# An attention and feed-forward block on one Trainium2 core: the loop over head groups written out, and the gates and the second modulation moved later in the setup

## Chip, cores and metric

The kernel runs on 1 core of one Trainium2 chip. The metric is the device time of one execution in microseconds. The engines are TensorE (PE; its weight loads are PEld), VectorE (DVE), ScalarE (ACT), GpSimd (POOL) and SyncE (SP).

## The reference, cut to what matters

The input has 1024 tokens of width 256. A conditioning vector c gives six rows of 256 through one product. The attention has 20 heads with queries and keys from low-rank latents (96 and 64 wide).

```python
mod = (_silu(L0_c) @ L0_wmod).reshape(1, 6, 1, -1)
sa, ca, ga, sb, cb, gb = (mod[:, i] for i in range(6))
ga = (2 * (ga >= 0) - 1) * jnp.maximum(jnp.abs(ga), 0.25)      # gb likewise
h = _layernorm(x) * (1 + ca) + sa
x = x + ga * attention(h, w_q_a, w_q_b, w_kv_a, w_kv_b, w_o, g_q_a, g_kv_a)
h = _layernorm(x) * (1 + cb) + sb
x = x + gb * ffn(h, weight, bias)
```

The rows `sa`, `ca` (the first modulation) are needed at the very start. `ga` and `gb` (the gates) and `sb`, `cb` (the second modulation) are needed only from the output projection on.

## The kernel before

The program has a **setup**, five **head groups** of four heads, and an **end**.

The setup loads everything, normalises x, makes the latents, turns the weights and makes the absorbed weights `w_abs` (`absorb`, L748: query weights times key weights, group by group). Its evacuated PSUM results are numbered jobs (`JOBS`, L137): job i uses PSUM bank i mod 8, so a job waits until the job eight before it has been read. Jobs `mod2` (second modulation, L738: 16 matmul passes with one moving column) and `gate` (both gates, L740 to L746: 8 passes of 256 columns) stand ahead of `abs0`, the absorbed weights of group 0. ACT copies the gate's bank to `gtmp` (L531); DVE copies the modulation (`mod_columns`, L1002, second call L1025); POOL forms the two gates from `gtmp` in six instructions (L443 to L453), and after the first three remainders of group 0 it multiplies `wo` by `gate_a` (L460).

The second half of the setup is a hand-written order, `SETUP_MIX` (L148). It mixes two lists. `PRE` holds the pieces of group 0: projections `q0` to `q7` (L806 to L808, three matmuls each) and score maxima `m0` to `m15` (L816). `LATE` (L145) holds 16 value products `v` (L789), the absorbed weights of groups 1 to 4 (L753) and the turned feed-forward weight `fw` (L795). Around the change the order on PE and ACT is: ... `q5`, three `v`, `m0`, `abs1`, `m1`, `abs2`, `m2`, `abs3`, `m3`, `abs4`, `q6`, `fw`, `m4`, `m5`, `m6`, `m7`, `q7`, `m8` ... `m15`. DVE applies the rotary table to a projection (L1079 to L1085 whole for the first four; from `q4` on only L1070, and ACT swaps halves in L560 and L561, POOL multiplies and adds in L416 and L419). ACT rounds the sum to `q_hi` (L566) and POOL keeps the remainder `q_lo` (L426). DVE also makes `k_lo` (L1051) between `q7` and the maxima.

A group g has 36 units, one for each pair of a query tile and an earlier or equal key tile. PE makes the scores of a unit (L883 to L888), ACT their exponentials (L636), PE the value products and row sums (L903, L913), and between them PE, DVE, ACT and POOL prepare group g+1 (projections, rotary, maxima). The groups run through `group_loop`:

```python
with eng.Fori(0, NG // 2) as it:
    for par in range(2):
        body(it * 2 + par, par, True)
body(NG - 1, (NG - 1) % 2, False)
```

So on each of PE, ACT, DVE and POOL two groups are the body of a hardware loop that runs twice, and the fifth group is written out behind it. The last group has the output projection (L827), the second normalisation and its turns (L835) among its units. The end scales to fp8, multiplies and stores.

Of the kernel before, what the change touches and what calls it, by code (L numbers as in the profile page):

```python
# [22 lines left out]
P = 128  # L23
# [114 lines left out]
for _name, _n, _eng in (("mod1", 1, "dve"), ("xT", 2 * KH, "dve"), ("wqT", 8, "act"), ("lat", 4, "act"), ("wkT", 6, "act"),  # L138
                        ("mod2", 1, "dve"), ("gate", 1, "act"), ("abs0", 1, "act"),
                        ("qT", NCH, "dve"), ("kT", NCH, "act")):  # L140
# [28 lines left out]
def build(nc, x_d, wqa_d, wqb_d, wkva_d, wkvb_d, wo_d, gq_d, gkv_d, fw_d, fb_d, c_d, wmod_d,  # L169
          ident_d, trig_d, tabc_d, tabs_d, mask_d, mask_kq_d, out_d):  # L170
    ctx = ExitStack()
    with ctx:
# [52 lines left out]
        gtmp = sb("gtmp", [P, 2, 2 * HID], F32, setup)  # L225
        wv = sb("wv", [P, NH * VD], F32, setup)
# [9 lines left out]
        cvec = sb("cvec", [P, KH], F32, setup)  # L236
        cexp = sb("cexp", [P, KH], F32, setup)
        csil = sb("csil", [P, KH], F32, setup)
        csil_bc = sb("csil_bc", [P, KH, P], F32, setup)
# [143 lines left out]
        def _(pool):  # L383
# [57 lines left out]
            pool.wait_ge(act_read, evacuated(FIRST_JOB["gate"]))  # L441
# [13 lines left out]
            for i in range(1, HG):  # L455
                remainder(0, 0, i - 1)

# [5 lines left out]
            front[0] = (wo_ready, 1)  # L463
            for i in range(HG, NPJ):
                add(0, i)
                remainder(0, 0, i - 1)
            remainder(0, 0, NPJ - 1)
# [17 lines left out]
            group_loop(pool, body)  # L485
# [7 lines left out]
        def _(act):  # L493
# [36 lines left out]
            job = FIRST_JOB["gate"]  # L530
            bank_to(job, gtmp[:, 0, :], ps[:, job % 8, 0:2 * HID])  # L531
# [3 lines left out]
            def weights(sg):  # L535

                if isinstance(sg, int):
                    act.wait_ge(act_read, evacuated(FIRST_JOB["abs0"]))
                    act.wait_ge(rope_w, 1)
                    src = w_abs[:, sg * HG:(sg + 1) * HG, :]  # L540
                else:
                    act.wait_ge(q_hi_done, sg * NPJ)
                    src = w_abs[:, bass.ds(sg * HG, HG), :]
                nc.scalar.activation(wst_hi[:, :].rearrange("p (h n) -> p h n", h=HG), src, ACT.Copy).then_inc(w_hi, 1)

            def values(sg, par):
                if isinstance(sg, int):
                    act.wait_ge(act_read, late_read(len(LATE) - 1))
                    src = v_all[:, :, sg * HG * VD:(sg + 1) * HG * VD]
                else:  # L550
                    act.wait_ge(av_done, NP_ + (sg - 1) * NU)
                    src = v_all[:, :, bass.ds(sg * HG * VD, HG * VD)]
                nc.scalar.activation(vst[:, par, :, :], src, ACT.Copy).then_inc(v_done, 1)
# [25 lines left out]
            def late(l):  # L579

                kind, i = LATE[l]
                b = ps[:, LATE_BANKS[l % 4], :]
                act.wait_ge(late_ready, l + 1)
                if kind == "abs":
                    dst, src = w_abs[:, i * HG:(i + 1) * HG, 0:KVL], b[0:QL, 0:HG * KVL].rearrange("p (h n) -> p h n", h=HG)
                elif kind == "v":
# [78 lines left out]
            group_loop(act, body)  # L665
# [11 lines left out]
        def _(pe):  # L677
# [7 lines left out]
            def modulation(job, parts):  # L685

                b = open_job(job)
# [4 lines left out]
                last.then_inc(job_ready, 1)  # L692
# [3 lines left out]
            modulation(FIRST_JOB["mod1"], (0, 1))  # L696
# [39 lines left out]

            pe.wait_ge(in_wmod2, 16)
            modulation(FIRST_JOB["mod2"], (3, 4))  # L738
            pe.wait_ge(c_sil, 2)
            b = open_job(FIRST_JOB["gate"])  # L740
            for n, part in enumerate((2, 5)):
                for kk in range(KH):
                    last = nc.tensor.matmul(b[:, n * HID:(n + 1) * HID], csil_bc[:, kk, :],
                                            wmod[:, kk, part * HID:(part + 1) * HID],
                                            start=(kk == 0), stop=(kk == KH - 1))
            last.then_inc(job_ready, 1)  # L746

# [29 lines left out]
            def late(l):  # L777
# [5 lines left out]
                if kind == "abs":  # L783
                    last = absorb(b, i)
                elif kind == "v":
# [156 lines left out]
            group_loop(pe, body)  # L942
# [23 lines left out]
        def _(dve):  # L966
# [34 lines left out]

            def mod_columns(job, n):  # L1002
                cols = slice(n * half_mod, (n + 1) * half_mod)
                dve.wait_ge(job_ready, job + 1)
                n = step(V.tensor_scalar_add(modp[:, cols], ps[:, job % 8, 0:half_mod], 1.0))
                V.tensor_copy(modc[:, cols], ps[:, job % 8, 0:half_mod]).then_inc(dve_read, 1)
                return n

            after(mod_columns(FIRST_JOB["mod1"], 0))
            dve.wait_ge(dve_read, evacuated(FIRST_JOB["mod1"]))  # L1010

# [13 lines left out]
            mod_columns(FIRST_JOB["mod2"], 1)  # L1025
# [27 lines left out]
            def weights(sg):  # L1053

                dve.wait_ge(w_hi, sg + 1)
                if isinstance(sg, int):
                    src = w_abs[:, sg * HG:(sg + 1) * HG, :]
                else:
                    src = w_abs[:, bass.ds(sg * HG, HG), :]
                V.tensor_tensor(wst_lo[:, :].rearrange("p (h n) -> p h n", h=HG), src,  # L1060
                                wst_hi[:, :].rearrange("p (h n) -> p h n", h=HG).bitcast(F32), ALU.subtract).then_inc(w_lo, 1)
# [104 lines left out]
            def normalise(g, qt):  # L1166
# [3 lines left out]
                else:  # L1170
# [3 lines left out]
                dst = (oT[:, g * S + qt * P:g * S + (qt + 1) * P] if isinstance(g, int)  # L1174
                       else oT[:, bass.ds(g * S + qt * P, P)])
# [20 lines left out]
            group_loop(dve, body)  # L1196
# [80 lines left out]
```

## Time and profile before

| what | value |
|---|---|
| median of 3 runs | 476.03 us (475.19 to 477.06) |
| the profiled execution | 478.9 us |
| its span, first to last instruction | 476.8 us (2.1 us lie around it) |
| mean granted TensorE clock | 0.937 of full speed |
| busy | PE 416.4, DVE 355.7, ACT 251.5, POOL 192.2 us |

The profiled execution is 2.9 us above the median. A granted clock of 1.00 is 2.4 GHz and of 0.50 is 1.2 GHz; TensorE has these two levels here. Matmuls are pipelined, so the time of one in a row overlaps the next; the distance from start to start is what one costs.

### The profile page before, as it was taken

How to read it: one execution, taken by the hardware profiler on the slowest of the kernel's cores; microseconds unless marked ns; L12 is line 12 of the kernel's file. 1: busy time of each engine (PE TensorE's matmuls, PEld its weight loads, DVE VectorE, ACT ScalarE, POOL GpSimd, SP SyncE). 2: the span in 40 equal slices, each digit the busy share in tenths (PEclk: the TensorE clock that was granted, in tenths of full speed). 3: DMA queues.
4: the chain of work that ended last, by engine and by line, in shares of the span. 5: the costliest groups of instructions: out<-in, count | busy, mean ns of one | idle time of the engine just before them, and what ended most of it. 6: DMA issues, size and time to landing. Idle time of an engine off the chain costs nothing.

```text
span 476.8 us, 10743 instructions
## 1 busy us (share of the span) xinstructions
PE 416.4 (87%) x3618; PEld 315.2 (66%) x3618; DVE 355.7 (75%) x804; ACT 251.5 (53%) x519; POOL 192.2 (40%) x151
## 2 busy tenths in 40 slices
PE   0499759799999999999699999999999999999913
PEld 0499539557777777677467777676777777777601
DVE  3327771768899688899468899689899668986667
ACT  0143552656667836676627576846676622434240
POOL 1205564614824616652705833716662602211112
PEclk9997985599999999999989999999999999999955
DMA  8990000000000000000000000000000110000002
GB/s 226 205 291 0 2 1 0 0 2 2 2 2 1 2 2 1 2 2 1 5 2 2 2 2 1 2 2 1 2 2 1 44 47 2 2 0 1 1 0 88
DMA packets 7675, 11.42 MB, mean 24 GB/s; under 512 B 2081, under 2 KB 6562, under 8 KB 7458
## 3 DMA queue, kind: packets, MB, share of 16 engines
q1 hardware_dynamic: 5282, 8.72, 6.8%
q10 hardware_dynamic: 2336, 1.97, 1.4%
q8 instruction: 32, 0.52, 0.5%
q14 instruction: 25, 0.20, 0.1%
HBM read 9.64 MB, written 1.05 MB: 22 GB/s over the span
## 4 chain that ended last, share of the span: by engine, by line
PE 77%; DVE 9%; issue 5%; ACT 4%; ACTq 3%; POOL 1%; DVEq 0%
PE ps L816 11%; PE ps L903 10%; PE ps L883 9%; PE ps L886 8%; PE ps L884 8%; PE ps L885 8%; PE ps L827 4%; PE ps L913 4%; ACTq L503 2%; PE ps L806 2%; PE ps L753 2%; PE ps L888 2%; ACT swapped L561 2%; PE ps L807 2%; PE ps L808 2%
## 5 line engine op out<-in xcount | busy, mean ns | idle before, releaser
L636 ACT ACTIVATE probs<-ps 128x512 f32<-128x512 f32 x180 | 106.5, 595 | 136.3 <-PE ps L886 100.9
L416 POOL TENSOR_TENSOR swapped<-swapped,tab_sin 64x512 f32<-64x512 f32 x36 | 48.9, 1359 | 152.2 <-ACT swapped L561 152.0
L1092 DVE CUSTOM_DVE_ANT_0 ps<-ps,mask 128x512 f32<-128x512 f32 (+3 forms) x160 | 77.8, 495 | 23.0 <-PE ps L816 22.7
L816 PE MATMUL ps<-k_hi,q_hi 128*128 128x512 f32 (+2 forms) x240 | 86.6, 409 | 5.1 <-ACT swapped L561 3.7
L883 PE MATMUL ps<-q_hi,k_hi 128*128 128x512 f32 x180 | 75.8, 421 | 5.6 <-issue 4.5
L884 PE MATMUL ps<-q_lo,k_hi 128*128 128x512 f32 x180 | 71.4, 397 | 0.0
L886 PE MATMUL ps<-shift,ones_r 128*128 128x512 f32 x180 | 71.2, 396 | 0.0
L885 PE MATMUL ps<-q_hi,k_lo 128*128 128x512 f32 x180 | 71.2, 395 | 0.0
L1164 DVE TENSOR_TENSOR added<-added,probs 128x512 f32<-128x512 f32 x70 | 69.8, 997 | 0.6
L816 PEld LDWEIGHTS ps<-k_hi,q_hi 128*128 128x128 f32 x240 | 45.5, 198 | 27.2 <-issue 11.1
L1172 DVE RECIPROCAL rec<-ps 128x128 f32<-128x128 f32 x40 | 38.3, 957 | 31.6 <-PE ps L913 31.2
L426 POOL TENSOR_TENSOR q_lo<-q_full,q_hi 128x512 fp32r<-128x512 f32 x40 | 56.3, 1408 | 10.3 <-ACT q_hi L566 7.4
L1095 DVE TENSOR_REDUCE row_part<-ps 128x1 f32<-128x512 f32 x80 | 54.6, 682 | 0.0
L903 PE MATMUL ps<-probs,vst 128*32 128x128 f32 x1440 | 53.8, 277 | 0.0
L419 POOL TENSOR_TENSOR q_full<-q_full,swapped 64x512 f32<-64x512 f32 x36 | 51.8, 1438 | 2.8
L576 ACT ACTIVATE shift<-neg_ident,row_max 128x128 fp32r<-128x128 f32 x160 | 50.8, 391 | 0.6 <-DVE row_max L1092 0.4
L903 PEld LDWEIGHTS ps<-probs,vst 128*32 128x32 f32 x1440 | 35.9, 109 | 20.5 <-issue 19.5
L883 PEld LDWEIGHTS ps<-q_hi,k_hi 128*128 128x128 f32 x180 | 34.0, 189 | 14.1 <-issue 6.0
L886 PEld LDWEIGHTS ps<-shift,ones_r 128*128 128x128 f32 x180 | 34.1, 189 | 8.2
L885 PEld LDWEIGHTS ps<-q_hi,k_lo 128*128 128x128 f32 x180 | 34.1, 189 | 8.0
L884 PEld LDWEIGHTS ps<-q_lo,k_hi 128*128 128x128 f32 x180 | 34.1, 189 | 3.4
L566 ACT ACTIVATE q_hi<-q_full 128x512 fp32r<-128x512 f32 x40 | 25.1, 626 | 12.1 <-DVE q_full L1085 9.7
(155 smaller groups left out, 574.4 us busy)
## 6 DMA issues: line engine op xcount, KB each, us to landing
wqb<-in_L_attn_w_q_b_dram SPq DMA_DIRECT2D x1, 1920.0 KB, 18.4
wkvb<-in_L_attn_w_kv_b_dram SPq DMA_DIRECT2D x1, 1120.0 KB, 22.8
x<-_attn_hidden_states_dram SPq DMA_DIRECT2D x2, 512.0 KB, 6.2
wmod<-in_L_wmod_dram ACTq DMA_DIRECT2D x1, 1024.0 KB, 29.3
x<-_attn_hidden_states_dram SPq DMA_DIRECT2D x1, 1024.0 KB, 5.5
out_dram<-oT SPq DMA_DIRECT2D x4, 256.0 KB, 2.3
wo<-in_L_attn_w_o_dram SPq DMA_DIRECT2D x1, 640.0 KB, 28.4
wmod<-in_L_wmod_dram ACTq DMA_DIRECT2D x1, 512.0 KB, 7.6
```

The lines of the kernel that those rows point to most:

```text
L419: nc.gpsimd.tensor_tensor(q, q, half, ALU.add).then_inc(q_sum, 1)
L426: nc.gpsimd.tensor_tensor(q_lo[par][:, j, c * CH:(c + 1) * CH], q_full[:, i % NTR, :], q_hi[par][:, j, c * CH:(c + 1) * CH].bitcast(F32), ...
L636: nc.scalar.activation(probs[:, u % NP_, :], score_bank(u), ACT.Exp, scale=SCALE).then_inc(exp_done, 1)
L816: return nc.tensor.matmul(b[:, 0:wide], q_hi[par][:, j, qt * P:(qt + 1) * P], k_hi[:, k0:k0 + wide], start=True, stop=True)
L883: nc.tensor.matmul(b, k_hi[:, keys], q_hi[par][:, :, cols], start=True, stop=False)
L884: nc.tensor.matmul(b, k_hi[:, keys], q_lo[par][:, :, cols], start=False, stop=False)
L885: nc.tensor.matmul(b, k_lo[:, keys], q_hi[par][:, :, cols], start=False, stop=False)
L886: last = nc.tensor.matmul(b, ones_r[:, :], shift[:, qt, :, :], start=False, stop=(kt < qt))
L903: last = nc.tensor.matmul(ps[VD * j:VD * (j + 1), ob, 0:P], vst[:, par, kt, VD * j:VD * (j + 1)], probs[:, u % NP_, j * P:(j + 1) * P], st ...
L1092: last = V.tensor_tensor_reduce(b[:, 0:w], b[:, 0:w], mask[:, CH - w:], 1.0, LOWEST, ALU.add, ALU.max, accum_out=dst)
L1095: last = V.tensor_reduce(dst, b[:, 0:w], AX.X, ALU.max)
L1164: V.tensor_tensor(added[:, qt % 2, :], sofar, probs[:, u % NP_, :], ALU.add).then_inc(add_done, 1)
```

## The change

The loop is replaced by five written-out groups on every engine (`all_groups`). `mod2` and `gate` are no longer jobs of the setup's first half; they become late pieces between `abs4` and `fw`, so that the order becomes `q6`, `gate`, `m4`, `mod2`, `m5`, `fw`, `m6`, `m7`, `q7`. ACT evacuates both. POOL forms the gates and multiplies `wo` behind the last remainder of group 0. DVE adds the 1 to the modulation at the head of the last group. Some small tiles of the setup move in memory.

```diff
-for _name, _n, _eng in (..., ("wkT", 6, "act"), ("mod2", 1, "dve"), ("gate", 1, "act"), ("abs0", 1, "act"),
+for _name, _n, _eng in (..., ("wkT", 6, "act"), ("abs0", 1, "act"),
...
-LATE = [("v", i) for i in range(2 * NT)] + [("abs", g) for g in range(1, NG)] + [("fw", 0)]
+LATE = [("v", i) for i in range(2 * NT)] + [("abs", g) for g in range(1, NG)] + [("gate", 0), ("mod2", 0), ("fw", 0)]
...
-        def group_loop(eng, body):
-            with eng.Fori(0, NG // 2) as it:
-                for par in range(2):
-                    body(it * 2 + par, par, True)
-            body(NG - 1, (NG - 1) % 2, False)
+        def all_groups(body):
+            for g in range(NG):
+                body(g, g % 2, g < NG - 1)
...   POOL
-            pool.wait_ge(act_read, evacuated(FIRST_JOB["gate"]))
+            for i in range(1, HG):
+                remainder(0, 0, i - 1)
+            front[0] = (q_lo_done, NTR + HG - 1)
+            for i in range(HG, NPJ):
+                add(0, i)
+                remainder(0, 0, i - 1)
+            remainder(0, 0, NPJ - 1)
+            pool.wait_ge(q_lo_done, NTR + NPJ)
+            pool.wait_ge(act_read, late_read(LATE.index(("gate", 0))))
             gate, sign = gtmp[:, 0, :], gtmp[:, 1, :]
             ...   (six gate instructions, then wo times gate_a, as before)
-            front[0] = (wo_ready, 1)
-            for i in range(HG, NPJ):
-                add(0, i)
-                remainder(0, 0, i - 1)
-            remainder(0, 0, NPJ - 1)
+            pool.wait_ge(wo_ready, 1)
...   PE
-            pe.wait_ge(in_wmod2, 16)
-            modulation(FIRST_JOB["mod2"], (3, 4))
-            (gate matmuls)
...   PE, in late()
+                elif kind == "gate":
+                    (the same gate matmuls)
+                elif kind == "mod2":
+                    last = modulation(b, (3, 4))
...   DVE
-            mod_columns(FIRST_JOB["mod2"], 1)
...   DVE, last group
+                    dve.wait_ge(act_read, late_read(LATE.index(("mod2", 0))))
+                    after(step(V.tensor_scalar_add(modp[:, half_mod:], modc[:, half_mod:], 1.0)))
```

## Rows read from the trace of the kernel before

**Rows 1.** The page: shares of the chain that ended last, by engine.
```profile
PE 77%; DVE 9%; issue 5%; ACT 4%; ACTq 3%; POOL 1%; DVEq 0%
```

**Rows 2.** Chain that ended last: start us, us, what. One place in three groups.
```profile
177.60 0.79 PE ps L903 x24
...
234.55 4.55 issue
...
251.61 0.79 PE ps L903 x24
...
319.70 0.79 PE ps L903 x24
```

**Rows 3.** Timeline at the loop's return: start us, us, engine, line [idle before].
```profile
239.10 0.54 PE L883 MATMUL ps<-q_hi,k_hi 128*128 128x512 f32 x1 [4.55 <-issue]
...
239.76 0.69 DVE L1060 TENSOR_TENSOR wst_lo<-w_abs,wst_hi 96x512 fp32r<-96x512 f32 x1 [3.74 <-issue]
```

**Rows 4.** Waits of PE in the written-out last group, 374 to 455 us, all.
```profile
PE ps L835 <- DVE xn L1113: 2.5, 1, 2.5
```

**Rows 5.** Timeline of the setup's first half, around the moved jobs.
```profile
38.46 1.95 PE L690 MATMUL ps<-csil,wmod 128*128 128x1 f32 x16
...
40.27 2.62 PE L743 MATMUL ps<-wmod,csil_bc 128*128 128x256 f32 x8
...
44.04 1.93 POOL L443 TENSOR_SCALAR gtmp<-gtmp 128x512 f32<-128x512 f32 x1
44.09 1.37 DVE L1036 TENSOR_TENSOR qn<-qa,rstd 128x768 f32<-128x768 f32 x1 [1.01 <-POOL rstd L439]
```

**Rows 6.** Timeline around the multiplication of wo, 61 to 70 us.
```profile
61.23 0.69 DVE L1085 TENSOR_TENSOR q_full<-q_full,swapped 64x512 f32<-64x512 f32 x1 [0.25 <-DVE swapped L1081]
...
63.95 2.91 POOL L460 TENSOR_TENSOR wo<-wo,gate_a 128x1280 f32<-128x1280 f32 x1
...
64.31 3.10 DVE L1085 TENSOR_TENSOR q_full<-q_full,swapped 64x512 f32<-64x512 f32 x1 [0.25 <-DVE swapped L1081]
...
69.87 2.50 PE L789 MATMUL ps<-wv,kT 128*128 128x320 f32 x4 [4.33 <-ACT v_all L591]
```

**Rows 7.** Windows: stretch, length, busy of each engine, PEclk, DMA share, GB/s.
```profile
58.00:60.00 2.00, 0.52 (x3) 0.12 (x2) 1.81 (x3) 1.13 (x3) 0.35 (x1) 1.00 0.00 0
...
68.50:70.00 1.50, 0.13 (x1) 0.13 (x1) 0.23 (x1) 1.46 (x4) 0.50 (x1) 0.58 0.01 5
70.00:83.00 13.00, 13.00 (x70) 12.22 (x71) 1.43 (x8) 4.52 (x11) 7.09 (x6) 0.50 0.00 0
...
90.00:96.00 6.00, 4.17 (x9) 2.71 (x9) 6.00 (x17) 4.21 (x12) 5.69 (x5) 0.50 0.00 0
```

**Rows 8.** Timeline of PE, 25 us and 75 to 88 us.
```profile
25.50 4.58 PE L713 MATMUL ps<-ident,wqb 96*96 96x96 f32 x40
...
75.21 2.71 PE L753 MATMUL ps<-wkT,wqT 96*96 96x64 f32 x16
...
83.91 0.63 PE L807 MATMUL ps<-qc_lo,wst_hi 96*128 96x512 f32 x1
84.33 0.63 PE L808 MATMUL ps<-qc_hi,wst_lo 96*128 96x512 f32 x1
...
87.06 0.55 PE L816 MATMUL ps<-k_hi,q_hi 128*128 128x256 f32 x1 [0.60 <-ACT swapped L561]
```

**Rows 9.** Chain that ended last, in the last group: start us, us, what.
```profile
391.52 2.16 PE ps L827 x10
```

**Rows 10.** Timeline: POOL's last gate, k_lo on DVE, POOL from 95.8 us on.
```profile
52.06 0.73 POOL L453 TENSOR_TENSOR gate_b<-gtmp 128x256 f32<-128x256 f32 x1
...
89.53 2.37 DVE L1051 TENSOR_TENSOR k_lo<-kT,k_hi 128x512 fp32r<-128x512 f32 x2
...
95.83 1.29 POOL L426 TENSOR_TENSOR q_lo<-q_full,q_hi 128x512 fp32r<-128x512 f32 x1
110.42 1.28 POOL L416 TENSOR_TENSOR swapped<-swapped,tab_sin 64x512 f32<-64x512 f32 x1 [13.31 <-ACT swapped L561]
```

More of the change, by code:

```diff
@@ L138 @@
 for _name, _n, _eng in (("mod1", 1, "dve"), ("xT", 2 * KH, "dve"), ("wqT", 8, "act"), ("lat", 4, "act"), ("wkT", 6, "act"),
-                        ("mod2", 1, "dve"), ("gate", 1, "act"), ("abs0", 1, "act"),
+                        ("abs0", 1, "act"),
                         ("qT", NCH, "dve"), ("kT", NCH, "act")):
@@ L225, in build @@
         gtmp = sb("gtmp", [P, 2, 2 * HID], F32, setup)
+        cvec = sb("cvec", [P, KH], F32, setup)
+        cexp = sb("cexp", [P, KH], F32, setup)
+        csil = sb("csil", [P, KH], F32, setup)
+        csil_bc = sb("csil_bc", [P, KH, P], F32, setup)
         wv = sb("wv", [P, NH * VD], F32, setup)
@@ L235, in build @@
         qcT = sb("qcT", [QL, S], F32, setup)
[L236 to L239, printed above, removed]
         gq = sb("gq", [QL, 1], F32, setup)
@@ L453, in _ @@
                 nc.gpsimd.tensor_tensor(to[:, :], gate[:, cols], sign[:, cols], ALU.mult).then_inc(gates_ready, 1)
-            for i in range(1, HG):
-                remainder(0, 0, i - 1)
             pool.wait_ge(gates_ready, 2)
@@ L483, in body @@
                         remainder(g + 1, 1 - par, PROJ_STEP.index(u - HI_DELAY - 1))
-            group_loop(pool, body)
+            all_groups(body)
             for t in range(0, NT, 4):
@@ L663, in body @@
                         values(g + 1, 1 - par)
-            group_loop(act, body)
+            all_groups(body)
             act.wait_ge(inv_ready, 1)
@@ L691, in modulation @@
                                                 csil[:, kk:kk + 1], start=(kk == 0), stop=(kk == KH - 1))
-                last.then_inc(job_ready, 1)
+                return last
             pe.wait_ge(in_wmod, 16)
             pe.wait_ge(c_sil, 1)
-            modulation(FIRST_JOB["mod1"], (0, 1))
+            modulation(open_job(FIRST_JOB["mod1"]), (0, 1)).then_inc(job_ready, 1)
             pe.wait_ge(in_ident, 16)
@@ L735, in _ @@
                     last.then_inc(job_ready, 1)
-            pe.wait_ge(in_wmod2, 16)
-            modulation(FIRST_JOB["mod2"], (3, 4))
[L739 to L746, printed above, removed]
             def absorb(b, g):
@@ L784, in late @@
                     last = absorb(b, i)
+                elif kind == "gate":
+                    pe.wait_ge(in_wmod2, 16)
+                    pe.wait_ge(c_sil, 2)
+                    for n, part in enumerate((2, 5)):
+                        for kk in range(KH):
+                            last = nc.tensor.matmul(b[:, n * HID:(n + 1) * HID], csil_bc[:, kk, :],
+                                                    wmod[:, kk, part * HID:(part + 1) * HID],
+                                                    start=(kk == 0), stop=(kk == KH - 1))
+                elif kind == "mod2":
+                    last = modulation(b, (3, 4))
                 elif kind == "v":
@@ L940, in body @@
                         n += 1
-            group_loop(pe, body)
+            all_groups(body)
             pe.wait_ge(amax_ready, 1)
@@ L1000, in _ @@
             half_mod = 2 * KH
[L1002 to L1010, printed above, removed]
+            job = FIRST_JOB["mod1"]
+            dve.wait_ge(job_ready, job + 1)
+            n = step(V.tensor_scalar_add(modp[:, 0:half_mod], ps[:, job % 8, 0:half_mod], 1.0))
+            V.tensor_copy(modc[:, 0:half_mod], ps[:, job % 8, 0:half_mod]).then_inc(dve_read, 1)
+            after(n)
+            dve.wait_ge(dve_read, evacuated(job))
             for i in range(2 * KH):
@@ L1055, in weights @@
                 dve.wait_ge(w_hi, sg + 1)
[L1056 to L1059, printed above, removed]
+                src = w_abs[:, sg * HG:(sg + 1) * HG, :]
                 V.tensor_tensor(wst_lo[:, :].rearrange("p (h n) -> p h n", h=HG), src,
@@ L1173, in normalise @@
                 dve.wait_ge(rec_done, g * NT + qt + 1)
-                dst = (oT[:, g * S + qt * P:g * S + (qt + 1) * P] if isinstance(g, int)
-                       else oT[:, bass.ds(g * S + qt * P, P)])
+                dst = oT[:, g * S + qt * P:g * S + (qt + 1) * P]
                 V.tensor_tensor(dst, ps[:, ob, 0:P], rec[:, qt % 2, :], ALU.mult).then_inc(norm_done, 1)
@@ L1194, in body @@
                         n += 1
-            group_loop(dve, body)
+            all_groups(body)
             def fstep(ins):
```

21 lines of the change are left out of this document (8 added, 13 removed).

## The prediction

> **What bounds the kernel now.** I read the chain that ended last first, because it says whose time the span is: PE holds 77% of it [rows 1], so outside the setup only what delays PE counts. The 5% under "issue", time in which an engine waited for nothing that the profile shows, is what I looked up next. The chain in order of time has one long such piece between the groups: 4.55 us at 234.55 us [rows 2]. The timeline at that place shows that it is no ordinary wait: PE stands still for 4.55 us and DVE for 3.74 us, both released by "issue" [rows 3]. It lies where the second group ends and the third begins, which is where the loop returns to its head. Between the first and the second group, inside the loop's body, the chain has no such piece. One group apart the same batch of value products starts at 177.60, 251.61 and 319.70 us [rows 2]: 74.01 us over the return and 68.09 us over the next boundary.
>
> The setup is the other stage to read, since all moved work lies there. I read its timeline engine by engine, then its windows for TensorE's clock. Up to about 52 us DVE and ACT hand the latents on; to 67 us DVE is the bound with the whole rotary pieces; from 70 to 83 us PE is busy for 13.00 of 13.00 us at a granted clock of 0.50, that is 1.2 GHz; from 90 to 96 us DVE is busy for 6.00 of 6.00 us [rows 7]. So what PE gets to do between 70 and 90 us is paid in full, and what POOL does is free, except where it holds up DVE.
>
> **The change part by part.** The sum is made against the profiled execution, 478.9 us, which is 2.1 us more than its span and 2.9 us above the median; I carry the difference over to the median unscaled.
>
> *The loop's return.* Without a loop nothing jumps. The return costs 74.01 - 68.09 = 5.9 us, of which 4.55 us are the stand-still and the rest is what follows it. I take -5.9 us. The bounds are -4.5 us (only the stand-still) and -6.1 us. That written-out code runs without such stops is seen in the last group, which is written out already: between 374 and 455 us PE has one wait that ends on something other than a semaphore's ordinary turn, 2.5 us for DVE, and none on "issue" [rows 4]. Register arithmetic for the loop's waits goes too; the steady pace of PE inside the loop is that of its matmuls, so I cost it at nothing, hidden under the matmuls in PE's queue.
>
> *The two jobs leave the first half.* On PE 1.95 us of `mod2` and 2.62 us of `gate` go from 38.46 to 42.9 us [rows 5]. They are hidden there: the way onward leads over DVE's statistics, POOL's power and `qn`, which starts at 44.09 us [rows 5], and PE waits for that. Cost or gain 0; the same for ACT's copy of the gate and DVE's two small copies. POOL's first gate instruction, at 44.04 us, lies on top of `qn`: `qn` has 768 elements in 1.37 us [rows 5] where an addition of 512 elements takes 0.69 us [rows 6], which gives 1.03 us. I take -0.35 us; bounds 0 and -0.35.
>
> *POOL's multiplication of wo leaves the setup's middle.* It runs from 63.95 to 66.86 us, and DVE's fourth L1085, which takes 0.69 us elsewhere, takes 3.10 us and ends when POOL is done [rows 6]. ACT's rounding, its swap, its copies of the `v` banks and PE's next matmul at 69.87 us, after 4.33 us of idle time, stand behind it [rows 6]. I take 0.69 - 3.10 = -2.4 us for everything behind; nothing else was as late, because POOL's own next work waited for ACT too. Bounds: 0 if another wait takes over, and -3.4 if PE does its first microsecond of `v` at the full clock.
>
> *Gate and mod2 in the second half.* They come between `q6` and `q7` on PE, in the stretch at half clock. The gate has 8 passes of 256 columns. A projection's matmul of 512 one-pass columns costs 84.33 - 83.91 = 0.42 us from start to start there [rows 8], and a 256-column fp32 pass costs the same (in the last group ten such passes stand in 2.16 us at full clock [rows 9], 0.22 us each, half of that). So 8 x 0.43 = 3.4 us at half clock and 1.7 us at the full one. `mod2` is bound by its weight loads: 1.95 us at full clock [rows 5]. At half clock the nearest row is the absorbed weights, 16 passes in 2.71 us with slightly smaller weights [rows 8]; the bounds are 1.95 and 3.9 us (twice). I take 2.7. Together 6.1 us, bounds 3.7 and 7.3. They fill PE's 0.60 us of waiting for the swap of `q6` ahead of `m7` [rows 8], so 5.5 us reach `q7`. Behind `q7` stand its rotary on DVE, `k_lo` and all maxima from `m8` on, and DVE has no slack from there to the first probabilities; so 5.5 us are paid, bounds 3.1 and 6.7. ACT's two copies wait in ACT's queue at the place where it waits for `q7` anyway.
>
> *k_lo.* Its two instructions take 2.37 us [rows 10] against 0.69 us for an addition of 512 elements that nothing holds up [rows 6], because POOL works at the same time on the sum of `q6`. With `q7` 5 us further from `q6`, POOL is through with it. I take -1.0 us, bounds 0 and -1.0.
>
> *POOL's gates behind the last remainder.* In the setup they lasted from 44.04 [rows 5] to 52.79 us [rows 10], 8.75 us, and wo 2.91 us [rows 6], together 11.7 us. The cover is POOL's idle time between its last remainder (over at 97.12 us) and its first rotary work for group 1 at 110.42 us: 13.31 us [rows 10]. Both ends move with the setup, so 1.6 us of cover are left and the cost is 0. Queued behind POOL's wait for the gate's copy are only these instructions and then group 1's sums. If the cover were gone, ACT would stand in its rounding of group 1's first query, with the exponentials behind it, and PE would wait for those: each microsecond past the slack costs up to one, so up to 1.5 us for a chain stretched by a tenth or two.
>
> A rule speaks against this place. The row first: one DVE addition of two SBUF tiles waited 2.4 us for a POOL instruction [rows 6]. The Trainium skill (SBUF — State Buffer, Who interferes with whom) says that a VectorE instruction with two SBUF inputs and a GpSimd instruction that reads SBUF exclude each other for their whole length, and group 0 has such additions beside the moved gates. By the rule the two engines lengthen each other there; by the row alone the length is 11.7 us as in the setup, where both lay side by side already.
>
> *The last group's head on DVE* gains one addition of four columns, hidden under the units that PE has ahead. 0.
>
> The sum: -5.9 - 0.35 - 2.4 + 5.5 - 1.0 = -4.15 us, so 474.75 us for the profiled execution and 476.03 - 4.15 = 471.9 us for the median. All terms at their lower bounds would give 468.3 us, all at their upper ones 478.2 us; since they are independent, I give the likeliest case 469.0 to 474.5 us as its own range.
>
> **The rivals.**
>
> *The clock stays up.* It fell to 0.58 in 68.5 to 70 us after PE had been idle since 65.5 us [rows 7], and was back only behind the maxima. With wo's multiplication gone that idle time is 4.33 - 2.4 = 1.9 us. In 58 to 60 us PE was busy for only 0.52 of 2.00 us and the clock stayed at 1.00 [rows 7]. Against it: the absorbed weights keep PE from ever being as busy with columns as in a group, and the clock never rose during them. If it stays at 2.4 GHz: a block of absorbed weights needs 16 x 0.115 = 1.8 us by the turns of 25.5 us (40 in 4.58 [rows 8]) instead of about 2.5 between its neighbours, 4 x 0.7 = 2.8, the maxima between 0.4; four `v` passes 1.2; `q6` and `q7` 0.6 each; gate 1.7; mod2 0.75; `fw` and the maxima behind it 1.0. That is 9 us: 463 us; half of it, when the clock falls on the way, 467 us.
>
> *The change doesn't do what it says: the stop remains.* If the stand-still came from fetching code at that place rather than from the jump, the written-out groups have it too, perhaps at other places. For it: the rows name only "issue". Against it: the last group's row. Then -5.9 is gone: 477.8 us.
>
> *POOL is late: slower.* If the moved gates and additions of DVE hold each other up, POOL's chain grows past 13.3 us, and four sums and roundings of group 1 follow each other with little room, so that ACT stands several times. From 4.2 + 1.6 us, that is a chain of 17.5 us or half as long again, the gain is used up; at twice its length, 23.4 us, it is 10.1 us late: 471.9 + 10.1 = 482 us. Against it: most of what DVE does at the head of a group (maxima, reciprocals, rotary) reads PSUM.
>
> **How the numbers follow.** The likeliest case 0.53, the clock staying up wholly or in part 0.28, the stop remaining 0.11, POOL late 0.08. The predicted time is 471.9 us. The range 463.5 to 476.0 leaves out the lower tail of the clock case (about 0.05), half of the remaining stop (0.06) and POOL late. About 0.5% (2.4 us) is what a measurement of this kernel tells from no change; it lies at 473.65 and 478.4 us. Faster: the clock case and 0.47 of the likeliest, 0.75. Same: the rest of the likeliest and the remaining stop, 0.17. Slower: 0.08.
>
> **What would show it.** In the profile of the changed kernel: no "issue" piece of microseconds on PE between groups two and three, and four boundaries of about 68 us; the fourth L1085 at 0.7 us; PE's idle time before the late `v` near 2 us; `q7` later against `q6` by about 5.5 us; `k_lo` near 1.4 us; POOL's wo multiplication over before group 1's first rotary work, and no wait of ACT for POOL's sum in group 0. Wrong would make it: a granted clock of 1.00 between 70 and 90 us, stops on "issue" elsewhere, or ACT standing at its first roundings for group 1.

## The result and the profile after

The changed kernel takes 460.76 us in the median (457.24 to 464.58, 4 executions) against 475.75 us before, 15.0 us less; the ratio is 0.9608 [0.9573, 0.9643]. The forecast was 471.9 us. Two of the four executions lie at 457.2 and 457.3 us and two, set apart as slow, at 464.2 and 464.6 us, and this ratio, like those below, leaves the slow ones out. The profile shown here is of the execution at 457.34 us, with a span of 455.4 us; a profile of the longer kind stands under e12.

The chain that ended last has kept its shares, PE 78% and issue 4% against 77% and 5% [rows 1]:

```profile
PE 78%; DVE 9%; issue 4%; ACT 4%; ACTq 3%; POOL 1%; DVEq 0%
```

In order of time, the batch of value products that stood in [rows 2]:

```profile
163.98 0.79 PE ps L901 x24
...
231.28 0.79 PE ps L901 x24
...
298.66 0.79 PE ps L901 x24
```

The two distances are 67.30 and 67.38 us, where [rows 2] had 74.01 and 68.09: the return of the loop no longer shows, and the group behind it is shorter too.

The timeline of the second half of the setup answers [rows 6, 8]:

```profile
58.63 2.50 PE L787 MATMUL ps<-wv,kT 128*128 128x320 f32 x4 [0.71 <-ACT v_all L591]
...
66.53 1.57 PE L741 MATMUL ps<-wkT,wqT 96*96 96x64 f32 x16
...
70.93 0.47 PE L804 MATMUL ps<-qc_hi,wst_hi 96*128 96x512 f32 x1
...
71.70 1.89 PE L778 MATMUL ps<-wmod,csil_bc 128*128 128x256 f32 x8
...
73.55 1.84 PE L689 MATMUL ps<-csil,wmod 128*128 128x1 f32 x16
...
76.13 0.40 PE L804 MATMUL ps<-qc_hi,wst_hi 96*128 96x512 f32 x1
```

A block of absorbed weights takes 1.57 us, where [rows 8] had 2.71; `q6` starts at 70.93 and `q7` at 76.13 us. The windows tell why (stretch, length, busy of PE, PEld, DVE, ACT, POOL, granted clock, DMA share, GB/s):

```profile
58.00:62.00 4.00, 3.37 (x7) 2.38 (x8) 3.08 (x5) 2.45 (x6) 1.27 (x1) 0.50 0.01 2
62.00:64.00 2.00, 2.00 (x5) 1.14 (x5) 0.69 (x1) 1.94 (x5) 1.26 (x1) 0.50 0.00 0
64.00:71.00 7.00, 6.96 (x73) 6.53 (x71) 1.43 (x8) 3.67 (x9) 6.34 (x6) 1.00 0.01 2
71.00:77.50 6.50, 6.50 (x43) 5.73 (x41) 2.81 (x10) 4.51 (x11) 3.38 (x3) 1.00 0.00 0
```

The clock was 1.00, that is 2.4 GHz, from 64 to 77.5 us, all through the absorbed weights and both moved jobs; before it stood at 0.50 there [rows 7]. It had been down (0.58 in 57 to 58 us, then 0.50 up to 64 us), over the last projections of the first half and the `v` products. DVE's timeline, then POOL's:

```profile
48.00 0.69 DVE L1069 TENSOR_TENSOR q_full<-ps,tab_cos 128x512 f32<-128x512 f32 x1 [1.23 <-PE ps L806]
...
59.96 0.69 DVE L1075 TENSOR_TENSOR q_full<-q_full,swapped 64x512 f32<-64x512 f32 x1 [0.24 <-DVE swapped L1071]
...
77.70 1.40 DVE L1044 TENSOR_TENSOR k_lo<-kT,k_hi 128x512 fp32r<-128x512 f32 x2
```

```profile
84.58 1.94 POOL L451 TENSOR_SCALAR gtmp<-gtmp 128x512 f32<-128x512 f32 x1
...
92.69 2.95 POOL L465 TENSOR_TENSOR wo<-wo,gate_a 128x1280 f32<-128x1280 f32 x1
...
97.94 1.29 POOL L414 TENSOR_TENSOR swapped<-swapped,tab_sin 64x512 f32<-64x512 f32 x1 [2.30 <-ACT swapped L557]
```

The fourth rotary addition takes 0.69 instead of 3.10 us [rows 6], `k_lo` 1.40 instead of 2.37 [rows 10]. POOL's gates and `wo` run from 84.58 to 95.64 us, and POOL then still waits 2.30 us for its first rotary work of group 1.

### The profile page after: what moved, and what is told of

Read it like the earlier page. It is cut to its first block, busy times and chain, and to the rows that moved or that the text cites. A ratio compares the mean times of both kernels' runs of the same rounds, so it can differ in the third digit from the quotient of the medians.

```text
span 455.4 us, 9562 instructions
## 1 busy us (share of the span) xinstructions
PE 405.5 (89%) x3618; PEld 306.0 (67%) x3618; DVE 351.2 (77%) x803; ACT 251.0 (55%) x520; POOL 190.6 (42%) x151
## 3 DMA queue, kind: packets, MB, share of 16 engines
q10 hardware_dynamic: 2336, 1.97, 1.4%
## 4 chain that ended last, share of the span: by engine, by line
PE 78%; DVE 9%; issue 4%; ACT 4%; ACTq 3%; POOL 1%; DVEq 0%
PE ps L814 11%; PE ps L901 10%; PE ps L881 9%; PE ps L884 8%; PE ps L882 8%; PE ps L883 8%; PE ps L825 4%; PE ps L911 4%; PE ps L804 2%; PE ps L886 2%; PE ps L806 2%; PE ps L805 2%; ACTq L504 2%; ACT swapped L557 2%; PE ps L723 1%
## 5 line engine op out<-in xcount | busy, mean ns | idle before, releaser
L814 PE MATMUL ps<-k_hi,q_hi 128*128 128x512 f32 (+2 forms) x240 | 84.2, 394 | 4.2 <-ACT swapped L557 3.7
L814 PEld LDWEIGHTS ps<-k_hi,q_hi 128*128 128x128 f32 x240 | 43.5, 189 | 25.2 <-issue 10.6
```

The costliest lines, as they stand in the source:

```text
L814: return nc.tensor.matmul(b[:, 0:wide], q_hi[par][:, j, qt * P:(qt + 1) * P], k_hi[:, k0:k0 + wide], start=True, stop=True)
```

## The experiments

Below, "first exponentials" is the start of the first `probs` on ACT, the end of the setup for this purpose, and the distance of `q6` to `q7` is between the starts of their first matmuls.

**Loop alone, moves alone, and one move alone.** The three share one chip and a before of 476.82 us.

*e1: the kernel before with the loop written out, nothing moved.*

```diff
-            with eng.Fori(0, NG // 2) as it:
-                for par in range(2):
-                    body(it * 2 + par, par, True)
-            body(NG - 1, (NG - 1) % 2, False)
+            for g in range(NG):
+                body(g, g % 2, g < NG - 1)
```

> Only the loop is written out; gates, second modulation and the multiplication of wo stay where they were. Theory A (the loop costs only its return): the boundary of groups two and three shrinks from 74.0 to about 68.0 us and nothing else moves, so 475.75 - 5.9 = 469.8 us. Theory B (the loop's body itself is slower too, as the changed kernel's groups of 67.3 us instead of 68.0 suggest): 0.7 us less in each of the first three groups and 0.5 in the fourth on top, so 467.2 us. Under both the setup is unchanged: the clock falls in PE's idle time of 4.3 us near 65 to 70 us and stays at 1.2 GHz until the last maxima.

Measured: 466.79 us, ratio 0.9781 [0.9736, 0.9826]. First exponentials at 94.70 us; before's second profile, below, has 94.33. Chain in order of time, the batch of [rows 2]:

```profile
173.97 0.79 PE ps L898 x24
...
241.30 0.79 PE ps L898 x24
...
308.63 0.79 PE ps L898 x24
```

The distances are 67.33 us each. So the loop is worth 10.0 us by itself, and more than the return: the ordinary group is also shorter than the 68.09 us of [rows 2].

*e2: the changed kernel with the loop put back, so that only the moves are left.*

```diff
-            for g in range(NG):
-                body(g, g % 2, g < NG - 1)
+            with eng.Fori(0, NG // 2) as it:
+                for par in range(2):
+                    body(it * 2 + par, par, True)
+            body(NG - 1, (NG - 1) % 2, False)
```

> Only the moves: the loop is as before, gates, second modulation and wo's multiplication are at their new places. By my prediction's terms (half clock in the second half of the setup) the moves are worth +1.75 us: 477.5 us. By the rival of the clock (PE at 2.4 GHz while it does the absorbed weights, the gate and the second modulation) they are worth -6 to -9 us: 467 to 470 us. The loop's return still shows a stand-still of 4.5 us between groups two and three.

Measured: 464.27 us (462.72 to 473.39), ratio 0.9717 [0.9678, 0.9756]. Where my terms for the moves sum to a loss, they gain 12.5 us. Chain in order of time:

```profile
164.66 0.79 PE ps L906 x24
...
221.58 4.00 issue
...
238.08 0.79 PE ps L906 x24
...
306.02 0.79 PE ps L906 x24
```

The stand-still is back with the loop, 4.00 us, and the distances are 73.42 and 67.94 us. The window of the absorbed weights:

```profile
64.00:71.00 7.00, 6.55 (x71) 6.27 (x70) 1.43 (x8) 3.52 (x10) 6.25 (x5) 1.00 0.00 0
```

First exponentials at 84.95 us, as in the changed kernel (85.11). So the loop acts between the groups and the moves in the setup, and the whole of the setup's gain is the moves'. PE idles 1.92 us ahead of the last `v` here, and the clock stays up all the same:

```profile
62.95 1.34 PE L792 MATMUL ps<-wv,kT 128*128 128x320 f32 x4 [1.92 <-ACT v_all L596]
```

*e3: e1, and of the moves only POOL's multiplication of `wo`; the jobs and the gates stay early.*

```diff
+            front[0] = (q_lo_done, NTR + HG - 1)
...
+            remainder(0, 0, NPJ - 1)
...
+            pool.wait_ge(q_lo_done, NTR + NPJ)
             pool.wait_ge(gates_ready, 2)
...   (wo times gate_a, as before)
-            front[0] = (wo_ready, 1)
...
-            remainder(0, 0, NPJ - 1)
+            pool.wait_ge(wo_ready, 1)
```

> The loop written out and only the multiplication of wo moved behind the last remainder; the gates are formed early and both PE jobs stay early. If removing POOL's hold on DVE's addition is what keeps PE's idle time short and so the clock up during the absorbed weights, this has the whole gain of the setup and none of the cost of the two jobs in its second half: about 3 to 4 us below the complete change, 454 to 457 us. If the clock falls anyway, it has only the 2.4 us of the addition: 2.4 us below the kernel with only the loop written out, about 465 to 467 us.

Measured: 460.05 us (459.63 to 460.25), ratio 0.9649 [0.962, 0.9679], which lies in neither of the expected bands. The clock stayed up here too (absorbed weights 1.49 to 1.57 us, mean granted clock 0.952 to 0.962 in the four executions against 0.933 in three of e1's four). The surprise is ahead of it (timeline of PE and DVE):

```profile
35.15 3.57 PE L688 MATMUL ps<-csil,wmod 128*128 128x1 f32 x16 [2.80 <-DMA wmod<-in_L_wmod_dram]
...
38.76 0.16 DVE L1003 TENSOR_SCALAR modp<-ps 128x4 f32<-128x4 f32 x1 [4.15 <-PE ps L688]
```

The early `mod2` waits 2.80 us for its weights to land, DVE stands 4.15 us behind it, and the first rotary piece on DVE starts at 50.92 us where the changed kernel has 48.00. On the other side `q7` follows `q6` after 3.23 us instead of 5.20; but `k_lo` then takes 3.15 us instead of 1.40. So by these two profiles, both at full clock, the gate and `mod2` cost 1.97 us in `q7` and give back 1.75 us in `k_lo`.

*e4: the changed kernel again, beside those three.* Nothing is edited.

> The complete change once more, for a second profile. If its times differ from run to run because the clock falls at another place in the setup, this profile shows the fall and the rise at other places than 57.2 and 64.1 us, and a span that follows: 455 us where the absorbed weights run at 2.4 GHz throughout, about 462 us where they do not. If the difference lies in the start, ScalarE's last issue of a load ends near 16 us instead of 12.7 us and everything behind it is later by that.

Measured: 457.39 us (456.51 to 457.69), ratio 0.9593 [0.9562, 0.9624]. All executions belong to the group near 457. The complete change gains 19.4 us here; the loop alone (10.0) and the moves alone (12.5) add up to 3.1 us more. The return is not the same in every profile (5.5 us in e2, 5.9 and 7.1 in the two of the kernel before), which can make up to 1.6 us of that; the rest is open.

**What the clock follows, and how the profile before stands to others.** These share a before of 476.18 us.

*e5: the kernel before again, for a second profile.* Nothing is edited.

> The kernel before once more, for a second profile. If the profile on which the prediction rests was late at its start by chance (ScalarE's last issue of a load ended at 16.4 us there, at 10.7 to 12.8 us in every other kernel), this one starts near 12.5 us. Then the second modulation and the gate on PE meet the load that they need (it lands near 35 us), stand on the way of the queries, and the start gains the kernel before little: the first rotary piece at 49 to 50 us instead of 52.7, and a span near 474. If the late start belongs to this kernel, it is at 16.4 us again.

Measured: 476.57 us, ratio 1.0015 [0.9986, 1.0045], span 474.0 us. ACT's last load ahead of its work, first in the profile of before on which the prediction rests, then in this one (timeline):

```profile
5.33 11.05 ACTq L503 DMA_DIRECT2D wmod<-in_L_wmod_dram  x1
```

```profile
5.22 7.40 ACTq L503 DMA_DIRECT2D wmod<-in_L_wmod_dram  x1
...
35.06 2.22 PE L690 MATMUL ps<-csil,wmod 128*128 128x1 f32 x16 [0.83 <-DMA wmod<-in_L_wmod_dram]
...
37.15 3.37 PE L743 MATMUL ps<-wmod,csil_bc 128*128 128x256 f32 x8
...
39.60 0.95 DVE L1036 TENSOR_TENSOR qn<-qa,rstd 128x768 f32<-128x768 f32 x1
...
41.69 1.04 PE L765 MATMUL ps<-ident,qn 128*96 128x128 f32 x8
...
44.91 1.27 POOL L447 TENSOR_TENSOR gtmp<-gtmp 128x512 f32<-128x512 f32 x1
45.07 2.67 DVE L1051 TENSOR_TENSOR qc_lo<-qcT,qc_hi 96x512 fp32r<-96x512 f32 x2 [0.60 <-ACT qc_hi L602]
...
47.79 0.79 PE L806 MATMUL ps<-qc_hi,wst_hi 96*128 96x512 f32 x1 [1.85 <-DVE qc_lo L1051]
...
49.65 0.69 DVE L1079 TENSOR_TENSOR q_full<-ps,tab_cos 128x512 f32<-128x512 f32 x1 [1.91 <-PE ps L808]
```

In the first profile this load's issue was over 3.8 us later than in this one. With the start of e5 `qn` is there at 39.60 to 40.55 us, and PE, behind `mod2`, the gate and `abs0`, turns it only from 41.69 us; in the first profile the early jobs were done before `qn` came [rows 5]. The same places in the profile after:

```profile
40.78 1.94 PE L753 MATMUL ps<-ident,qn 128*96 128x128 f32 x8 [3.97 <-DVE qn L1029]
...
45.48 1.29 DVE L1044 TENSOR_TENSOR qc_lo<-qcT,qc_hi 96x512 fp32r<-96x512 f32 x2 [1.38 <-ACT qc_hi L602]
...
46.83 0.50 PE L804 MATMUL ps<-qc_hi,wst_hi 96*128 96x512 f32 x1 [0.47 <-DVE qc_lo L1044]
```

The turn starts 0.91 us earlier there but is over at 42.7 us in both, because it takes 1.94 us where e5 needs 1.04. What sets e5 back is `qc_lo` (the remainder of the latent queries), which has two of POOL's gate instructions beside it. e5's chain in order of time:

```profile
174.18 0.79 PE ps L903 x24
...
249.21 0.79 PE ps L903 x24
...
317.13 0.79 PE ps L903 x24
```

The distances are 75.03 and 67.92 us here, 74.01 and 68.09 in [rows 2].

*e6: e1 with 14 idle matmuls ahead of the 15th value product (index 14), where PE waits for ACT; their results are written over. POOL's multiplication stays where it was.*

```diff
+FILL_AT, FILL_SIDE, FILL_N = 14, 6, 14
...
+                if l == FILL_AT:
+                    pe.wait_ge(side_free, FILL_SIDE + 1)
+                    for _ in range(FILL_N):
+                        nc.tensor.matmul(side_bank(FILL_SIDE), wst_hi[:, 0:DK], qc_hi[:, 0:CH], start=True, stop=True)
```

> The kernel with only the loop written out (466.8 us), and on PE 14 matmuls of 512 columns into a free PSUM bank in the idle time of 4.3 us ahead of the absorbed weights; their result is overwritten and nothing else changes, DVE is still held by wo's multiplication. Theory of the clock: PE no longer idles, the clock stays at 2.4 GHz, the absorbed weights take 1.5 instead of 2.7 us each and the whole setup behind becomes shorter by 5 to 7 us: 460 to 462 us. Rival: the absorbed weights bring the clock down by themselves, as their columns are few; then nothing is gained: 466 to 468 us.

Measured: 460.92 us (460.46 to 461.9), ratio 0.969 [0.9635, 0.9745]: 5.9 us below e1, by work that computes nothing. Timeline, then the window behind:

```profile
61.43 3.14 DVE L1085 TENSOR_TENSOR q_full<-q_full,swapped 64x512 f32<-64x512 f32 x1 [0.24 <-DVE swapped L1081]
...
62.27 3.60 PE L779 MATMUL ps<-qc_hi,wst_hi 96*128 96x512 f32 x14
```

```profile
68.00:75.00 7.00, 6.55 (x71) 6.27 (x70) 1.43 (x8) 3.58 (x9) 6.33 (x5) 1.00 0.01 2
```

DVE still waits for POOL, 3.14 us, and the loss of the clock is gone (a block of absorbed weights takes 1.49 to 1.57 us). So it was PE's idle time behind the hold, and not the hold by itself, that the loss of the clock hung on.

*e7: the changed kernel with a multiplication of `wo` by ones at the old place on POOL, so that only the hold is back.*

```diff
+            pool.wait_ge(in_wo, 16)
...
+            nc.gpsimd.tensor_tensor(wo2, wo2, ones, ALU.mult).then_inc(hold_done, 1)
+            pool.wait_ge(hold_done, 1)
             front[0] = (q_lo_done, NTR + HG - 1)
```

> The complete change, with a multiplication of wo by ones put back on POOL at the old place (2.9 us, same size; the result stays what it was). It brings back only the hold on DVE's fourth addition. If that hold and the idle time behind it set the clock of the second half, the clock falls there and the cost is 2.4 us plus what the absorbed weights, the gate and the second modulation lose at 1.2 GHz, 8 to 11 us in all: 466 to 468 us. If the hold costs only itself: 460 us.

Measured: 465.93 us (469.7, 461.16, 460.64, 468.68, 465.93), ratio 0.9687 [0.9617, 0.9756]. The profiled execution, of 469.7 us, in its window of the absorbed weights:

```profile
70.00:80.00 10.00, 10.00 (x63) 10.00 (x62) 1.43 (x8) 2.40 (x7) 4.64 (x4) 0.50 0.00 0
```

So with the hold the clock falls in some executions and not in others; the mean clocks of the five go with it, 0.939 to 0.946 for the three long ones and 0.955 and 0.966 for the two short ones. Without the hold it falls too, in 6 of 18 executions (below), so these five alone do not say how much oftener the hold makes it fall.

*e8: the changed kernel with 8 idle matmuls ahead of the turn of `qn` and 10 ahead of two value products.*

```diff
+FILLS, EARLY = {9: (4, 7), 11: (5, 3)}, 8
...
+            for _ in range(EARLY):
+                nc.tensor.matmul(b, wmod[:, 0, 0:P], wmod[:, 1, 0:CH], start=True, stop=True)
             pe.wait_ge(qn_ready, 1)
...
+                if l in FILLS:
+                    side, n = FILLS[l]
...
+                    for _ in range(n):
```

> The complete change, and PE's idle time filled with matmuls into free banks: 8 fp32 ones of 512 columns while PE waits for the queries near 37 to 40 us, 7 and 3 ahead of late value products near 54 and 58 us. If the falls of the clock at 36.7 and 57.2 us come from this idle time and cost what follows them, the transposes of the queries and keys take 1.0 instead of 1.9 and 1.5 us and the late value products half: 2 to 4 us less, 453 to 455 us. If the fillers themselves get in the way of the first projection, it is slower by up to 2 us.

Measured: 460.88 us (460.03 to 466.9), ratio 0.972 [0.9631, 0.981]: slower than the changed kernel. The early ones pushed the first rotary piece to 52.23 us from 48.00. From that piece to the first exponentials both need the same, 37.10 and 37.11 us. So taking away the fall of the clock at 57 us in the profile after, as these matmuls did, gains nothing, their own time included.

**The rest of the moves.** These share a before of 473.82 us.

*e9: e7 and e6's 14 idle matmuls together.*

```diff
+            nc.gpsimd.tensor_tensor(wo2, wo2, ones, ALU.mult).then_inc(hold_done, 1)
...
+                if l == FILL_AT:                  (FILL_AT, FILL_SIDE, FILL_N as in e6)
+                    pe.wait_ge(side_free, FILL_SIDE + 1)
+                    for _ in range(FILL_N):
```

> The complete change with POOL's multiplication of the old size put back at the old place, as in the run before, whose times lay near 461 and near 469 us, and in addition 14 matmuls of 512 columns on PE in the idle time that the hold leaves ahead of the absorbed weights. If the times near 469 are those in which the clock fell in that idle time, they are gone: all times near 461 us, which is the hold alone, 3 to 4 us over the complete change. If they come from something else (a late load, say), they are still there.

Measured: 459.64 us (459.41 to 461.54), ratio 0.9729 [0.9653, 0.9805]. Nothing near 469 is left. From the first rotary piece to the end of the fourth addition it needs 15.12 us (47.91 to 63.03), e13 below 12.67 (49.13 to 61.80): the hold alone is worth 2.45 us.

*e10 and e11: `mod2` behind `m10` and `fw` behind `m12`, ahead of them only the gate (e10); gate, `mod2` and `fw` all behind `q7` (e11).* The edit is in the line that says how many late pieces stand behind each piece of `PRE` (first e10, then e11).

```diff
-    for _ in range({0: 2, 2: 2, 3: 2, 4: 3, 5: 3, 6: 3}.get(_n, 1)):
+    for _ in range({0: 2, 2: 2, 3: 2, 4: 3, 5: 3, 6: 3, 12: 0, 13: 0, 14: 0, 15: 0, 16: 0, 17: 0, 18: 0, 20: 0}.get(_n, 1)):
```

```diff
+    for _ in range({0: 2, 2: 2, 3: 2, 4: 3, 5: 3, 6: 3, 11: 0, 12: 0, 13: 0, 14: 0, 15: 0, 16: 0, 17: 0, 18: 0, 20: 0, 22: 0}.get(_n, 1)):
```

> The complete change, with the second modulation behind the maxima m10 and the turned feed-forward weight behind m12, where PE waits for the swap of q7 (1.4 us) and then for DVE. q7 is 2.4 us earlier and nothing else later: 455 us. If PE's time between q7 and m15 is as short as ahead of it, nothing is gained: 457 us.

Measured: 456.63 us (455.55 to 457.95), ratio 0.9644 [0.9571, 0.9717], the same as the changed kernel near 457. Its timeline:

```profile
76.56 2.76 DVE L1044 TENSOR_TENSOR k_lo<-kT,k_hi 128x512 fp32r<-128x512 f32 x2
...
77.17 1.60 POOL L424 TENSOR_TENSOR q_lo<-q_full,q_hi 128x512 fp32r<-128x512 f32 x1
```

`q7` follows `q6` after 3.52 us instead of 5.20, but `k_lo` then lies beside POOL's remainder and takes 2.76 instead of 1.40 us: what PE saves DVE loses.

> The same with the gate moved as well: gate behind m10, second modulation behind m12, feed-forward weight behind m14. q7 is 4.2 us earlier; PE then has 4.2 us of inserted work among the last maxima, where it waited for 1.4 us plus DVE's pace. If that covers it, 453 us; if PE becomes the bound there, 455 to 457 us, with DVE waiting for PE between m12 and m15.

Measured: 460.36 us (458.46 to 463.46), ratio 0.9717 [0.9638, 0.9797]. Its profile is of an execution with the clock at 0.50 from 64 to 82 us, so it does not say what the order is worth at full clock; no execution came below the changed kernel's.

*e12: the changed kernel a third time.* Nothing is edited.

> The complete change on the same chip as the two orders above, to compare them with: 457 us, or 464 us in a run where the clock falls during the absorbed weights.

Measured: 463.61 us (464.17, 463.05, 457.57, 464.29), ratio 0.9758 [0.9651, 0.9864]. The profile is of the execution at 464.17 us. Windows and timeline:

```profile
62.00:64.00 2.00, 0.22 (x1) 0.00 (x0) 0.97 (x2) 1.87 (x5) 0.26 (x1) 1.00 0.01 4
64.00:71.00 7.00, 6.88 (x41) 6.57 (x41) 0.72 (x4) 4.11 (x11) 6.61 (x6) 0.62 0.01 2
71.00:77.00 6.00, 6.00 (x36) 5.90 (x35) 0.72 (x4) 0.92 (x3) 0.73 (x1) 0.50 0.00 0
```

```profile
64.11 1.34 PE L787 MATMUL ps<-wv,kT 128*128 128x320 f32 x4 [1.90 <-ACT v_all L591]
...
77.58 2.75 PE L778 MATMUL ps<-wmod,csil_bc 128*128 128x256 f32 x8
...
80.28 1.84 PE L689 MATMUL ps<-csil,wmod 128*128 128x1 f32 x16
```

This is the course that I had taken for the likeliest: PE idles 1.90 us ahead of the late `v`, just what the prediction worked out for it, the clock falls in the window behind, and the absorbed weights run at half clock (2.71 us a block). The wait alone does not bring this about: e2, e3 and e10 have the same wait at the same place, 1.90 to 1.92 us, and a granted clock of 1.00 all through their absorbed weights. Even so `q7` follows `q6` after 6.70 us, not 9.6: the gate runs at half clock, the clock comes back about its end, and `mod2` takes the 1.84 us of full clock.

**A version meant to keep the clock.** Both share a before of 477.19 us.

*e13: the changed kernel with idle matmuls in three of PE's waits for ACT, 7, 3 and 7 of them.*

```diff
+FILLS, EARLY = {9: (4, 7), 11: (5, 3), 14: (6, 7)}, 0
...
+                if l in FILLS:
+                    side, n = FILLS[l]
+                    pe.wait_ge(side_free, side + 1)
+                    for _ in range(n):
+                        nc.tensor.matmul(side_bank(side), wst_hi[:, 0:DK], qc_hi[:, 0:CH], start=True, stop=True)
```

> The complete change, with PE's three short idle times ahead of the absorbed weights (near 54, 58 and 62 us) filled by 7, 3 and 7 matmuls of 512 columns into banks that are free; nothing early, nothing on DVE or POOL is changed. If the complete change has its two kinds of times, 457 and 464 us, because the clock falls in one of these idle times and stays down during the absorbed weights, all times of this kernel lie near 457 us. If something else makes the 7 us (the start, a load), some lie near 464 us. If the fillers run at 1.2 GHz in some runs, they take 3 us instead of 1.6 and these runs lie near 459 us.

Measured: 456.47 us (455.5 to 458.28, 6 executions), ratio 0.9582 [0.954, 0.9624]. The window of the absorbed weights:

```profile
65.00:72.00 7.00, 6.55 (x70) 6.20 (x69) 1.43 (x8) 3.81 (x9) 6.47 (x6) 1.00 0.00 0
```

*e14: the changed kernel a fourth time, on the same chip.* Nothing is edited.

> The complete change on the same chip, for the comparison: times near 457 and near 464 us.

Measured: 456.81 us (five of 455.8 to 457.61, one of 463.49), ratio 0.9582 [0.9535, 0.9629].

In its four measurements the changed kernel has 18 executions: 12 of 455.8 to 457.7 us, with a mean granted clock of 0.956 to 0.969, and 6 of 463.05 to 464.58 us with 0.944 to 0.950. The clock parts the two groups without overlap. e13 has 6 executions, none near 464, all at 0.957 to 0.969. That alone could be chance: six draws at 12 of 18 come out so 9 times in 100, and at the five of six of e14, on the same chip, 33 times in 100. With its row and with e6 and e9 beside it I take it for the clock being held; that it is a steadier version is inferred, not shown. It is no faster than the changed kernel where that keeps its clock.

## Why the prediction was wrong, step by step

The setup and the groups can be taken apart on before's second profile (e5, span 474.0 us) and the profile after (455.4 us). What the 18.6 us are made of:

| term | forecast | measured, us | from |
|---|---|---|---|
| loop's return | -5.9 | -7.1 | 75.03 - 67.92; the three looped profiles give 5.5 to 7.1 |
| rest of the loop | 0 | -2.3 | 280.96 us over four distances became 271.53, less the 7.1 |
| early jobs and gates, `qn` | -0.35 | -1.65 | first rotary piece 49.65, then 48.00 |
| hold by `wo` | -2.4 | -2.0 | fourth addition ends 64.30, then 60.65, less the 1.65 |
| clock in the absorbed weights | 0 | -4.85 | first of them to `q6`, 10.95, then 6.10 |
| gate and `mod2` to `q7` | +5.5 | +1.1 | `q6` to `q7`, 4.07, then 5.20 |
| `k_lo` | -1.0 | -0.97 | first exponentials against `q7`'s rotary |
| POOL's gates, last group | 0 | 0 | POOL waits 2.30 us behind them |
| other small shifts | 0 | -0.8 | what is left of 18.6 |

**The clock: wrong choice of the likeliest case.** The step that failed is the one which put TensorE at half clock through the second half of the setup. It was listed as the rival "the clock stays up", with the right reason, the shorter idle time, and got 0.28 against 0.53. The argument against it, that the clock never rose during the absorbed weights, did not apply: the clock did not have to rise among them but had to be up ahead of them. By its mean clock it was in 12 of 18 executions. In the table the absorbed weights (-4.85) and the gate with `mod2` (+1.1 instead of +5.5) come to 9.25 us, close to the 8.9 us by which the rival's 463 us lay below the forecast. But part of that match is luck, since the gate and `mod2` were sized too high at half clock too; one program's executions with and without the clock differ by 7 us. The executions that lost the clock, near 464 us, still lie 7.6 us below the 471.9 us forecast for that case, and those that kept it, near 457.3 us, 5.7 us below the rival's 463 us: those differences come from the other terms below. That the clock is what the setup gains by, beyond the hold itself, is shown by e6, where the hold stays and the clock holds, and by e3, which moves only the multiplication of `wo` out of the setup's middle and keeps the clock; e9 against e7 bears it out. What decides in a given execution whether the clock falls at 65 us is open. The length of PE's wait there does not decide it alone: e12 lost the clock behind 1.90 us, and e2, e3 and e10 kept it behind 1.90 to 1.92 us. The execution of the profile after waited only 0.71 us; it had half clock from 57 us, was busy for 2.00 of 2.00 us ahead of 64 us and got the full clock back there. Executions differ in when the setup's first work starts, but no run sets that alone.

**Gate and `mod2`: sized too high, also where the clock fell.** In e12, with the clock down, they push `q7` by 2.6 us (6.70 against 4.07), not 5.5. The forecast let the half clock last through both, as it had lasted before to the maxima; with the gate there it came back about the gate's end. At full clock their start-to-start costs were 1.54 and 1.70 us against my 1.7 and 1.95. And the net price is less still, since `k_lo` gets out of POOL's way by it, as e3 (3.15 us) and e10 (2.76) show.

**The loop: the return right, its pace wrong.** The return's -5.9 us lies in the 5.5 to 7.1 that three profiles show, and its stand-still comes and goes with the loop (e1, e2). The Trainium skill (Runtime: NRT & Kernel Launch, Instruction fetch mechanics) says that a taken branch to code outside the pages held has to fetch it before the engine goes on; the runs agree as to the place and give the size, 4.00 to 4.59 us of stand-still; that it is such a fetch no run here shows. Wrong was "hidden under the matmuls in PE's queue", the register arithmetic at nothing. Each of the other groups became 0.5 to 0.7 us shorter with the loop gone (67.96, 67.92 and 70.05 us to 67.26, 67.38 and 69.59), in e1 too, and not in e2 (67.98, 67.94 and 70.03). The profile counts 9562 instructions instead of 10743. That it is the register arithmetic is inferred; no run takes it away alone.

**The early jobs: right for one profile.** "Hidden there" holds in the profile that was read, whose start was late. With the start of e5 the jobs delay the turn of `qn` by 0.91 us, but this is made up, as the turn then runs at full clock. The 1.65 us arise behind it: beside POOL's gate instructions `qc_lo` takes 2.67 instead of 1.29 us, so the first projection starts 0.96 us later, and with PE idle for 1.85 us ahead of it this projection runs at half clock (0.50 from 48 to 52 us), 0.69 us more up to the first rotary piece. `qn`, to which the forecast gave its 0.35 us, takes 0.95 and 0.96 us. In e3 the jobs are on the path as well: `mod2` waits 2.80 us for its weights, and the turn starts at 44.29 us. Another start was not among the bounds.

**Right.** The hold (-2.4 forecast, -2.0 in the table, 2.45 between e9 and e13), `k_lo` (1.40 us, as forecast), and the cover of POOL's gates: 2.30 us are left, where 1.6 were forecast. The chain of gates and `wo` took 11.06 us beside DVE's work of group 0 against 11.7 before (11.2 in e5), so it was not lengthened; the Trainium skill's rule (SBUF — State Buffer, Who interferes with whom) made no visible difference there, while it agrees with the fourth addition, `qc_lo` and `k_lo`. Neither the remaining stop nor a late POOL came. One sum there was off without effect: a chain of 11.7 us stretched by two tenths is 14.0 us, 0.7 us past the cover of 13.3, not up to 1.5.

## What to carry to other kernels

A stretch at half clock is not a property of its work: ask what PE does ahead of it, since a wait there can go with a stretch of 10.95 us instead of 6.10, as here, and removing it then pays more than the wait itself. Price moved work at both clocks, and look at who gets out of whose way by it, before the likeliest case is chosen. And take the costs hidden in a setup from two profiles where the first loads set its pace, because one late start can hide work that is otherwise on the path.

## What the runs showed of the hardware

The same program had a granted clock of 1.00 or of 0.50 over the same 10 us of work, with 1.90 us of PE's idle time ahead of it in the execution that lost it, and the time differed by 7 us (457 and 464); the same idle time went with a kept clock in e2, e3 and e10. By its mean clock the kernel before did so too, if seldom: of 38 executions taken as the comparison, 3 were at 470.0 to 471.7 us with a mean clock of 0.944 to 0.954, and 35 at 473.3 to 480.2 us with 0.921 to 0.942. A DVE subtraction pair took 2.67 us beside POOL's gate instructions and 1.29 us without them. The issue of one load in ACT's queue lasted 11.05 us in one profile of the kernel before and 7.40 us in another. Idle matmuls took 5.9 us off a kernel whose hold on DVE they left in place (e6 against e1).
